# GELU of every tile and expert as one ScalarE function, in a four-layer transformer kernel on 8 cores

### What is the reference?

```python
def layer(x, c):
    shift1, scale1, gate1, shift2, scale2, gate2 = split(silu(c) @ w_ada + b_ada)
    h = norm(x) * (1 + scale1) + shift1
    q, k, v = split(h @ w_qkv + b_qkv)              # 16 heads of 9
    x = x + gate1 * (softmax(q @ k.T / 3) @ v @ w_proj + b_proj)
    h = norm(x) * (1 + scale2) + shift2
    m = gelu(h @ w1 + b1, approximate=True) @ w2 + b2       # 144 -> 576 -> 144
    return x + gate2 * m
# layer 1: RMS norms, normed q and k, tanh on the gates. layer 2: four experts (w1, b1, w2, b2 each),
# all four computed for every token, the best two of four weighted by a softmax. layer 3: normed q and k.
```

### What was edited?

The two Copy/Square passes, both VectorE passes and the Tanh go; one ScalarE function, `Gelu_apprx_tanh`, reads PSUM and writes `hid`. This function and Exp are not held in one table. The scheduler now carries the loaded table, adds up to 1.5 us to a step that needs the other one (less the time for which ScalarE was idle), and lowers the priority of such a step by 12 us. At a switch the program first runs the new function on one column, so that the load stands ahead of the wait for the data. The assumed lengths and all priorities are set anew, so every engine's order changes. The row of ones that carries the bias of w2 is now 1 in `hid`, and the scaling of w2's bias goes, and with it the whole `fold_mlp` step of the layer of experts. At the start, the clearing of `v_unit[0]` moves from GpSimd to ScalarE, one clearing of `q_rows` moves behind the first `xT` step, and the broadcast of silu(c) moves ahead on VectorE.

```diff
-    "inner": (("DVE", 0.83), ("ACT", 0.75)), "outer": (("DVE", 0.83),),
-    "fc1_last": (("PE", 0.48), ("ACT", 0.5)), "fc1_a": (("PE", 0.93),), "fc1_b": (("PE", 0.93), ("ACT", 1.15)),
+    "fc1_last": (("PE", 0.48), ("ACT", 0.3)), "fc1_a": (("PE", 0.93),), "fc1_b": (("PE", 0.93), ("ACT", 0.62)),
...
+TABLE = {"exp": ACT.Exp, "share": ACT.Exp, "logits": ACT.Exp, "fc1_last": ACT.Gelu_apprx_tanh, "fc1_b": ACT.Gelu_apprx_tanh}
+TABLE_LOAD = 1.5
+KEEP_TABLE = 12
...
+            def loads(part):
+                return part[1] == "ACT" and TABLE.get(part[0][0], table) != table
+            def wanted(part):
+                return asked(part) - KEEP_TABLE * loads(part)
...
-                if best is None or asked(part) > asked(best):
+                if best is None or wanted(part) > wanted(best):
...
+            if loads(best):
+                table = TABLE[kind]
+                took += max(0.0, TABLE_LOAD - (now - free_at[e]))
...
             for step in order["ACT"]:
                 kind, l = step[0], step[1]
+                if TABLE.get(kind, table) != table:
+                    table, tables = TABLE[kind], tables + 1
+                    act.activation(table_kept[:, tables:tables + 1], zero[:], table)
...
-                    act.activation(hid_x[0:FR, b, FC - 1], part, ACT.Copy, scale=0.5)
-                    act.activation(hid[0:FR, b, FC - 1], part, ACT.Square, scale=GELU_CUBE ** 0.5).then_inc(act_read, 1)
+                    act.activation(hid[0:FR, b, FC - 1], part, ACT.Gelu_apprx_tanh).then_inc(act_read, 1)
...
-                    act.activation(flat(hid_x[:, b, 0:FC - 1]), ps[:, WIDE], ACT.Copy, scale=0.5)
-                    act.activation(flat(hid[:, b, 0:FC - 1]), ps[:, WIDE], ACT.Square,
-                                   scale=GELU_CUBE ** 0.5).then_inc(wide_read, 1)
-                if kind == "inner":
-                    act.wait_ge(hid_inner, no(*step) + 1)
-                    m = flat(hid[:, hidden_buffer(*step[1:])])
-                    act.activation(m, m, ACT.Tanh, scale=2 * GELU_SCALE).then_inc(hid_tanh, 1)
+                    act.activation(flat(hid[:, b, 0:FC - 1]), ps[:, WIDE], ACT.Gelu_apprx_tanh).then_inc(wide_read, 1)
...
-                    dve.scalar_tensor_tensor(out=m, in0=m, scalar=1.0, in1=flat(hid_x[:, b]), op0=ALU.add,
-                                             op1=ALU.mult).then_inc(hid_inner if kind == "inner" else hid_ready, 1)
...
-                        pe.wait_ge(hid_ready, no("outer", l, t, e) + 1)
+                        pe.wait_ge(act_read, use(ACT_BANK, "fc1_last", l, t, e) + 1)
+                        pe.wait_ge(wide_read, use(WIDE_BANK, "fc1_a", l, t, e) + 1)
...
                     if kind == "fc1_last":
+                        if l == LAST:
+                            take(WIDE_BANK, wide_read, "fc1_a", *step[1:])
+                            turn_on(step, WIDE)
                         take(ACT_BANK, act_read, *step)
-                        turn_on(step, ACTB)
...
-                    if step == ("var", 0, 0, 0):
-                        link(pool.memset(v_unit[0][:], 0.0))
-                        signal(pool.memset(v_unit[0][:, :, :, HD:HD + 1], 1.0), units_made, 1)
+                        pool.wait_ge(units_made, 1)
+                        signal(pool.memset(v_unit[0][:, :, :, HD:HD + 1], 1.0), units_made, 2)
```

More of the change, by code:

```diff
@@ L58 @@
 TINY = 1e-24
-GELU_CUBE = 0.044715
-GELU_SCALE = (2 / math.pi) ** 0.5
 CLEAR = P // 2
@@ L63 @@
 MINUS_ONES = struct.unpack("f", struct.pack("I", 0xBF80BF80))[0]
-FAR = 32.0
 RMS, MOE, NORMED = 1, 2, (1, 3)
@@ L154 @@
 PARTS = {
-    "mods": (("PE", 2.0), ("DVE", 0.6)), "gate": (("PE", 0.55), ("ACT", 0.3)), "ada": (("PE", 1.5), ("ACT", 0.8), ("POOL", 1.5), ("DVE", 0.85)),
+    "mods": (("PE", 2.0), ("DVE", 0.55)), "gate": (("PE", 0.55), ("ACT", 0.3)), "ada": (("PE", 1.5), ("ACT", 0.8), ("POOL", 1.5), ("DVE", 0.85)),
     "var": (("DVE", 0.75), ("POOL", 0.6)), "xn": (("DVE", 0.35),), "xT": (("PE", 0.27), ("ACT", 0.8)),
@@ L180 @@
 INPUTS_AT = {("var", 0, 0, 0): 4.5, ("mods", 0, 0): 5.5, ("qkv", 0, 0): 6.5, ("var", 0, 1, 0): 8.4, ("var", 0, 2, 0): 8.4,
-             ("var", 0, 3, 0): 8.4, ("ada", 0, 1): 12.0, ("gate", 0, 0): 12.0, ("ada", 1, 0): 60.0, ("ada", 2, 0): 100.0}
+             ("var", 0, 3, 0): 8.4, ("ada", 0, 1): 44.0, ("gate", 0, 0): 40.0, ("ada", 1, 0): 60.0, ("ada", 2, 0): 100.0}
 HEAD_START = {
[L184 to L189, removed]
-}
+    "rows_q": -27, "spread_d": -13, "spread_a": 8, "turn_k": 3, "split_q": -7, "heads_q": -33, "mods": 12, "gate": 6,
+    "turn_early": -20, "max_rows": 20, "fc1_last": 14, "fc1_a": 43, "fc1_b": 14, "fc2_a": -11, "add": 10, "var": 41,
+    "head_rstd_q": -13, "exp": -9, "pv": -46, "pv_early": -44, "pv_late": -19, "oT": 32, "proj": -14, "out_copy": -17,
+    "turn_late": -22, "max_split": 41, "qkv": 17, "qkv_tail": 6, "max_late": 26, "share": 16, "route": 16,
+    "qkv_side_tail": 22, "xT": 22, "head_var": 56, "rows_k": -1, "qkv_side": 0, "turn_out": -6, "fc2": 38, "ada": -5,
+    "heads_k": 17, "outer": -2, "xn": 4, "fold_proj": 11, "scale_early": 2, "split_k": 4,
+}
+TABLE = {"exp": ACT.Exp, "share": ACT.Exp, "logits": ACT.Exp, "fc1_last": ACT.Gelu_apprx_tanh, "fc1_b": ACT.Gelu_apprx_tanh}
+TABLE_LOAD = 1.5
+KEEP_TABLE = 12
 HOP = 0.1
@@ L319, in chain_post @@
             put(("fc1_b", *s), (("fc1_a", *s), "PE"))
[L320 to L323, removed]
+            put(("fc2_a", *s), last(("fc1_b", *s)), last(("fc1_last", *s)), following("fc2_a", (("fc2", *s), "PE")),
+                last(("route", l, t)) if l == MOE else last(("fold_mlp", l)))
             last_fc2 = put(("fc2", *s), (("fc2_a", *s), "PE"))
@@ L338, in dependencies @@
         put(("fold_proj", l), gate_made(l, 0))
-        put(("fold_mlp", l), gate_made(l, 1))
+        if l != MOE:
+            put(("fold_mlp", l), gate_made(l, 1))
     for t in range(NT):
@@ L434, in plan @@
     lines, idle = {}, {}
-    ending, now, halves = [], 0.0, True
+    ending, now, halves, table = [], 0.0, True, ACT.Exp
     while any(waiting.values()) or ending:
@@ L569, in build @@
         pause = sb("pause", [P, 1])
-        zero = sb("zero", [P, 1])
+        zero, table_kept = sb("zero", [P, 1]), sb("table_kept", [P, 2 * P])
         half = sb("half", [P, 1])
         rstd = sb("rstd", [P, 2, 1])
-        hid_x = sb("hid_x", [P, 2, FC, P])
         hid = sb("hid", [P, 2, FC, P])
@@ L647, in build @@
         logits_psum, top_ready, gate_exp = sem("logits_psum"), sem("top_ready"), sem("gate_exp")
-        hid_psum, hid_squared, hid_inner, hid_tanh, hid_ready = (
-            sem(n) for n in ("hid_psum", "hid_squared", "hid_inner", "hid_tanh", "hid_ready"))
+        hid_psum = sem("hid_psum")
         mlp_psum, x_stored = sem("mlp_psum"), sem("x_stored")
-        head_var_ready, hid_last_psum = sem("head_var_ready"), sem("hid_last_psum")
+        head_var_ready, hid_last_psum = (sem(n) for n in ("head_var_ready", "hid_last_psum"))
         q_normed, k_rstd, q_rstd = sem("q_normed"), sem("k_rstd"), sem("q_rstd")
@@ L784, in _ @@
             sp.wait_ge(queries_cleared, 1)
-            sp.wait_ge(keys_cleared, FIRST_CLEARS)
+            sp.wait_ge(keys_cleared, NT)
             minus_rows(0)
@@ L797, in _ @@
                     sp.wait_ge(key_read, use(KEY_BANKS, *step) + 1)
+                    if step == ("rows_q", 0, NT - 1):
+                        sp.wait_ge(keys_cleared, FIRST_CLEARS)
                     for j in range(SPLIT):
@@ L1014, in _ @@
                         if t == 0 and e == 0:
-                            pe.wait_ge(mlp_folded, no("fold_mlp", l) + 1)
+                            if l == MOE:
+                                pe.wait_ge(w_in[l], 16)
+                            else:
+                                pe.wait_ge(mlp_folded, no("fold_mlp", l) + 1)
                         take(DVE_BANK, dve_read, *step)
                         turn_on(step, DVEB)
-                        pe.wait_ge(hid_ready, no("outer", l, t, e) + 1)
+                        pe.wait_ge(act_read, use(ACT_BANK, "fc1_last", l, t, e) + 1)
+                        pe.wait_ge(wide_read, use(WIDE_BANK, "fc1_a", l, t, e) + 1)
                     for c in range(3) if first_part else range(3, FC):
@@ L1078, in _ @@
                 clear(k_rows[0], t)
-            clear(q_rows, NT - 1)
+            units = v_unit[0][:].rearrange("p t h d -> p (t h d)")
+            act.activation(units, zero[:, 0:1].broadcast_to([P, NT * H * OC]), ACT.Copy).then_inc(units_made, 1)
             cleared = [s for s in order["ACT"] if s[0] == "out_copy"][0:NT]
+            table, tables = ACT.Exp, 0
             for step in order["ACT"]:
                 kind, l = step[0], step[1]
+                if TABLE.get(kind, table) != table:
+                    table, tables = TABLE[kind], tables + 1
+                    act.activation(table_kept[:, tables:tables + 1], zero[:], table)
                 if kind == "gate":
@@ L1147, in _ @@
```

(21 more changed lines are left out.)

### Where does the old version spend its time?

How to read it: one execution, slowest core, us unless ns; L and a number is a source line. 1 busy time by engine, 2 the same in 40 slices (tenths; PEclk the granted TensorE clock), 3 DMA queues, 4 the chain that set the end, 5 groups by cost and what they waited for, 6 DMA issues and landing times.

```text
span 443.5 us, 11220 instructions; the slowest of 8 cores (432.9 to 443.5 us)
## 1 busy us (share of the span) xinstructions
PE 391.2 (88%) x4233; PEld 283.5 (64%) x4233; DVE 308.8 (70%) x825; ACT 258.2 (58%) x616; POOL 108.8 (25%) x141
## 2 busy tenths in 40 slices
PE   7988989999978798999987899979999997896865
PEld 4646546777746454667866566668788884874534
DVE  6678878876567757987535778986868665668621
ACT  6565767667634563675873576655666763544622
POOL 4475002318953630021112010000002701203000
PEclk9998999999989898999999999999999999899998
DMA  7121340510121411000112110000000021010000
GB/s 141 50 71 49 89 152 2 180 71 16 49 65 39 134 32 33 2 3 3 28 35 61 37 38 27 2 1 2 3 2 1 3 62 32 0 31 0 3 1 7
DMA packets 11787, 17.29 MB, mean 39 GB/s; under 512 B 2060, under 2 KB 10553, under 8 KB 11586
## 3 DMA queue, kind: packets, MB, share of 16 engines
q1 hardware_dynamic: 11735, 16.58, 12.9%
HBM read 8.64 MB, written 0.07 MB: 20 GB/s over the span
## 4 chain that ended last, share of the span: by engine, by line
PE 60%; DVE 17%; ACT 9%; issue 5%; DMA 4%; POOL 3%; SPq 1%; ACTq 0%; DVEq 0%; POOLq 0%
PE ps L874 11%; PE ps L875 10%; PE ps L956 10%; PE ps L939 8%; PE ps L919 7%; PE ps L1020 7%; DVE mx L1300 6%; DMA q_rows<-mx_moving 3%; POOL hrstd L1562 3%; PE ps L855 2%; ACT probs L1110 2%; DVE hid L1412 2%; PE ps L870 1%; PE ps L966 1%; ACT hT L1135 1%
## 5 line engine op out<-in xcount | busy, mean ns | idle before, releaser
L1300 DVE TENSOR_REDUCE mx<-ps 128x2 f32<-128x512 f32 (+3 forms) x212 | 135.2, 674 | 28.6 <-PE ps L919 27.6
L1110 ACT ACTIVATE probs<-ps 128x512 f32<-128x512 f32 x208 | 115.2, 592 | 38.3 <-PE ps L939 37.7
L919 PE MATMUL ps<-k_rows,q_rows 128*128 128x256 bf16 (+4 forms) x320 | 74.7, 312 | 6.7 <-DVE mx L1300 4.7
L939 PE MATMUL ps<-q_rows,k_rows 128*128 128x128 bf16 x832 | 73.5, 224 | 7.6 <-DMA q_rows<-mx_moving 3.7
L939 PEld LDWEIGHTS ps<-q_rows,k_rows 128*128 128x128 bf16 x832 | 54.8, 100 | 28.1 <-ACT probs L1110 11.3
L1529 POOL TENSOR_TENSOR rstd<-mv,half 128x1 f32<-128x1 f32 x29 | 16.0, 553 | 217.8 <-DVE mv L1364 181.9
L956 PE MATMUL ps<-probs,v_unit 128*32 128x128 f32 x1664 | 63.0, 281 | 0.2
L1412 DVE SCALAR_TENSOR_TENSOR hid<-hid,hid_x 128x640 f32<-128x640 f32 x50 | 41.1, 826 | 28.3 <-ACT hid L1165 22.1
L874 PE MATMUL ps<-hT,main 128*128 128x128 f32 x250 | 51.5, 289 | 1.2 <-ACT hT_tail L1137 0.6
L1562 POOL TENSOR_TENSOR hrstd<-hvar,half 128x16 f32<-128x16 f32 x13 | 38.2, 2940 | 48.9 <-DVE hvar L1437 48.6
L875 PE MATMUL ps<-hT_tail,tail 128*128 128x128 f32 x250 | 50.0, 283 | 0.0
(11 more groups left out here) (180 smaller groups left out, 532.1 us busy)
## 6 DMA issues: line engine op xcount, KB each, us to landing
q_rows<-q_flat SPq DMA_DIRECT2D x39, 108.0 KB
k_rows<-k_flat SPq DMA_DIRECT2D x30, 108.0 KB
main<-in_main SPq DMA_DIRECT2D x1, 2666.0 KB, 11.1
main<-in_main SPq DMA_DIRECT2D x3, 720.0 KB, 5.8
ada<-in_ada SPq DMA_DIRECT2D x3, 432.0 KB
main<-in_main SPq DMA_DIRECT2D x4, 216.0 KB
q_rows<-mx_moving SPq DMA_DIRECT2D x40, 4.0 KB
ada<-in_ada SPq DMA_DIRECT2D x1, 288.0 KB
```

The costliest lines, as they stand in the source:

```text
L919: last = pe.matmul(bank[:, i * width:(i + 1) * width], q_rows[0:rows, t, first_head + i], k_rows[l % 2][0:rows, kts[0]:kts[-1] + 1, first_ ...
L939: last = pe.matmul(bank[:, i * P:(i + 1) * P], k_rows[l % 2][:, kt, g * G + i], q_rows[:, t, g * G + i], start=True, stop=True)
L1110: act.activation(flat(probs[:, n % RING]), ps[:, KEYB + bank % 2], ACT.Exp).then_inc(key_read, 1)
L1300: dve.tensor_reduce(mx[:, t, part, first_head:first_head + count], scores, AX.X, ALU.max).then_inc(max_read, 1)
```

### What were the times without the change?

| | before |
|---|---|
| median of 3 runs | 445.11 us |
| profiled execution: time; span of its slowest core | 445.29 us; 443.5 us |
| TensorE (PE) busy | 391.2 us (88%) |
| VectorE (DVE) busy | 308.8 us (70%) |
| ScalarE (ACT) busy | 258.2 us (58%) |
| GpSimd (POOL) busy | 108.8 us (25%) |
| idle matmuls of the identity, L855 | 23.2 us, 70 of them |
| granted TensorE clock, mean of the slowest core | 0.971 |

### Faster or slower?

Faster: a run takes 4.0% less time than it did.

The kernel after takes 426.24 us (median; 425.93 to 426.57), 0.9599 of the kernel before (95% interval 0.9568 to 0.9629): 17.8 us less on a base of 444 us (443.98 us is the median of the kernel before in the runs made beside the kernel after).

A forecast was written before the change was run, and what follows sets the result against it. The prediction took TensorE to bound most of the kernel. It summed end 3, VectorE passes 7, ScalarE passes 3 and row maxima 4, less 6 for table loads, to 11 us gained: 434 us, range 424 to 443 us.

The forecast's parts named there:

- Whether TensorE bounds the kernel: Whole kernel: TensorE bounds most of it, busy for 391.2 of 443.5 us, 23.2 us of that idle matmuls.
- The end, 3.0 us: Last GELU, wide bank's first pass to second product: 3.7 us shrink to about 0.7, gaining 3.0 us.
- The start, nothing to 1 us: Start of the kernel: counted as a gain of nothing to 1 us.
- GELU passes on the chain, 7 us of VectorE and 3 us of ScalarE: Other GELU passes on the chain: worth 7 us on VectorE and some 3 us on ScalarE.
- Row maxima, 4 us: VectorE's row maxima no longer queue behind GELU passes: perhaps 4 us gained of their 6% share of the chain.
- Table loads, 30 to 35 of them, 6 us lost: ScalarE: 30 to 35 loads, 38 to 45 us, about half in idle time; those delaying Exp lose some 6 us.
- The way to a slower kernel: 50 paired loads around urgent Exp steps, a third on the chain, regrouping starves TensorE: 452 us; slower by over 1% 0.09.

The follow-up runs named there:

- the repairs alone: Kernel before with old GELU and order, plus moved v_unit and q_rows clearings, earlier silu(c) broadcast, no identity matmuls after fc1's transposed input: 441.47 us, ratio 0.9952.

### Why was the prediction right in its direction and short in its size?

The forecast was 434 us, a gain of 11 us, within 424 to 443 us; the gain was 17.8 us, to 426.24 us. The main cause of the outcome is that the one-function GELU frees VectorE of 38.3 us and takes VectorE out of the path to the second MLP product (TensorE's wait for its input fell from 5.3 to 0.9 us), in an order set for it. Neither the GELU nor the priorities do it alone: with the old priorities the new GELU took 440.31 us, and with the new priorities the old GELU took 455.86 us. In the new order VectorE's time is scarce: with 50 passes of the same size put back on VectorE, read by nobody and every other step in its place, the kernel took 442.46 us, and 15.8 of the 17.8 us were gone. With the second MLP product waiting for these passes it took 455.73 us. Both are prices in an order that made no room for the passes.

The forecast's direction came from a right step, work taken off VectorE and off the path. Its size is partly luck: the sum charges 6 us for table loads that cost 0.3 us, counts parts of the chain as gains in full, and has no term for the order, though with the old priorities the runs show only 3.7 of the 17.8 us.

- **Whether TensorE bounds the kernel.** The forecast said that it bounds most of it. It holds: TensorE's share of the chain rose from 60% to 65%, and its busy time without idle matmuls fell by only 4.1 us (368.0 to 363.9 us, from 391.2 less 23.2 and 379.7 less 15.8).
- **The end, 3.0 us.** Right in size: from the first wide pass to the second product 3.70 us became 0.74 us, with the load hidden under the first product. On the slowest core the whole stretch from the transpose of the last MLP's input to the second product fell by more, from 9.47 us (430.11 to 439.58) to 4.72 us (415.51 to 420.23), but that compares different clocks: the matmuls of the first product (fc1) ran at a granted clock of 0.67 there before and 1.00 after. Between cores at 1.00 the stretch fell from 7.95 to 4.72 us, and with the repairs alone it was 7.67 us. So the idle matmuls moved ahead of their wait gave 0.3 us here, not the 1.04 us that they had on the slowest core's chain.
- **The start, nothing to 1 us.** The first Exp moved from 36.01 to 35.13 us: 0.9 us. All repairs together, at both ends, took the kernel before to 441.47 us, 2.1 us less.
- **GELU passes on the chain, 7 us of VectorE and 3 us of ScalarE.** As parts of the chain these are of the right size: the chain before held 8.8 us of VectorE's passes, none is left, and ScalarE's three long passes had 6.8 us in it (2.0, 2.7 and 2.2), where the one pass has 1.4 us; without the end that is 7.1 us of VectorE and 4.2 us of ScalarE. What they are worth in time was not measured by itself. The forecast added such parts up as gains, and that does not hold: VectorE and GpSimd together lost 40.7 us of the chain, and the span fell by 19.3 us.
- **Row maxima, 4 us.** This term was priced by the wrong measure, and the runs bound its size only loosely. The maxima's part of the chain fell from 26.2 to 17.8 us, 8.4 us, while TensorE's waits for them and their split fell by 2.5 us (11.6 to 9.1 us, idle matmuls included), so what they gained in time stays open. The step that failed priced VectorE's work by its share of the chain. A pass that is not on the chain still delays the maxima behind it: with VectorE's passes back but off every path, TensorE's waits for the maxima and their split, ahead of the score matmuls, grew from 5.9 to 14.9 us.
- **The new order.** The forecast had no term for it. With the old GELU the new priorities made the kernel slower, 455.86 us against 441.47 us, so they are no gain by themselves; with the new GELU they are worth 14.1 us (440.31 to 426.24 us). Taking VectorE's passes and the Tanh down to 16 of 640 columns in the old order gave 8.0 us beyond the repairs (433.33 us). So of the 17.8 us, 2.1 are repairs, 8.0 come out of the old order as it was, and 7.7 are left for the order set anew and the rest of the work that went; that last share isn't split further. With the old priorities the new GELU is as far on as the kernel after at 321 us, in the middle of the experts, and falls behind from there. The end of this loss, 7.0 us, is in the last layer. How much new priorities for the old GELU would have gained was not tried.
- **Table loads, 30 to 35 of them, 6 us lost.** The count was near (37, and 7.5 us of one-column instructions that the forecast left out, so ScalarE's busy time rose by 20.9 us where it was to stay). The price was wrong. The kernel after without any load, in the same order, took 425.48 us, 0.3 us less and within the interval. The loads stood in ScalarE's waits for TensorE, which grew by 44.8 us ahead of the GELU and Exp passes without them. The step that failed took half of the loads to stand in idle time; nearly all did.
- **The way to a slower kernel.** The forecast's 452 us needed 50 loads in pairs around urgent Exp steps, a third of them on the chain. There were 37, and taking them all out changed the time by 0.3 us.

### What carries over to other kernels?

An engine that is 70% busy and holds 17% of the chain can still be the scarce one: put its removed work back as dead work in the unchanged order and time that, besides reading the share of its lines in the chain. That gives the price in this order, not in an order made for the work. When a step's length changes in a kernel whose order is fixed ahead, set the order anew before judging the change; here the same GELU was worth 1.6 us with the old priorities and 15.7 us with its own. A table switch put as a one-column call ahead of the wait for the data costs next to nothing where ScalarE would wait there anyway (0.3 us for 37 of them here). Before reading the pace of a stretch as an effect of the change, compare the other cores: on some the clock differs.

### What did the runs show of the hardware that was not expected?

**A GpSimd clearing held up VectorE.** In the kernel before, the first normalization of x, 144 columns, took 1.92 us while GpSimd cleared `v_unit[0]` (the timeline: start, length, engine, line, what; before, then after):

```profile
7.26 1.92 DVE L1378 TENSOR_SCALAR xn<-X,mv,rstd 128x144 f32<-128x144 f32 x1 [0.55 <-POOL rstd L1529]
7.28 1.80 POOL L1531 MEMSET v_unit<- 128x2048 f32 x1
```

```profile
7.67 0.35 DVE L1387 TENSOR_SCALAR xn<-X,mv,rstd 128x144 f32<-128x144 f32 x1 [0.75 <-POOL rstd L1525]
```

With the clearing on ScalarE (1.91 us there) the same instruction takes 0.35 us. It took 1.92 us on all 8 cores of the kernel before, and 0.35 us on all 8 with the repairs alone. The Trainium skill, page "SBUF — State Buffer", section "Who interferes with whom", says that a VectorE instruction in a two-port mode and a GpSimd instruction exclude each other from a shared pair of ports for a whole instruction. These rows agree with the exclusion: VectorE's instruction ends at 9.18 us, 0.10 us after the clearing. That it ran in such a mode no run here shows.

**The same instructions ran at different clocks on different cores.** At the end of the kernel before, on its slowest core, TensorE waited for 1.15 us before the transpose and 0.95 us before the idle matmuls; the granted clock was 0.81 from 430 to 432 us and 0.56 from 432 to 435 us, although TensorE was busy for all of the latter. That is near the lower of its levels, 1.2 of 2.4 GHz. The windows of before (window, its length, busy us of PE, PEld, DVE, ACT and POOL, then the granted clock):

```profile
430.00:432.00 2.00, 0.94 (x4) 0.38 (x5) 0.06 (x1) 0.80 (x2) 0.00 (x0) 0.81 0.00 0
432.00:435.00 3.00, 3.00 (x16) 2.91 (x15) 0.00 (x0) 0.43 (x2) 0.00 (x0) 0.56 0.00 0
```

On core 0 of the same execution TensorE waited for 1.16 and 0.94 us at the same two places, and the fc1 matmuls behind them ran at 1.00, in 2.39 us; on the slowest core they took 3.51 us at 0.67. The clock fell there on 3 of the 8 cores. Moving the idle matmuls ahead of their wait is not what decides it: it fell on none of the cores with the repairs alone, on 1 in the kernel after (0.58 over fc1, 4.10 against 2.47 us), on 5 with the new GELU and the old priorities, and on 4 with VectorE's passes back off the path. What decides it stays open.
